# An attention and mixture-of-experts layer: the routed sum split between VectorE and TensorE, and the offset of a token to itself taken from one column

## The diff under test

The routed sum of a pair of token rows was a product and seven multiply-adds for each of two rows of 128, in PSUM, on VectorE. Now one VectorE operation multiplies the pair's sixteen gathered rows by their gates in place, TensorE adds them in PSUM by eight matmuls with the identity, and VectorE adds the base as before. The places move too: the multiplications stand ahead of item 3 (of the next step) and item 11, the sums on TensorE behind items 2 and 11. In both halves, items 14 and 15 have seven distances in place of eight: the eighth, the token's distance to itself, is a constant, whose Gelu is computed once a column, and TensorE reads that column broadcast over 512.

```diff
+            def distances(n):
+                return 7 if n >= 14 else 8
...
                     # GpSimd, route(): gathers
-                            pool.wait_ge(sum_round, 2 * ROUND * (s - first - 1) + ROUND * (j // 2 + 1))
+                            pool.wait_ge(routed_summed, 2 * (s - first - 1) + j // 2 + 1)
...
                             pool.tensor_tensor(
-                                item_buffer(n), windows(par, ty, d0, 8),
-                                s_win[:, par, ty, PAD:PAD + TC].unsqueeze(1).to_broadcast([P, 8, TC]),
+                                item_buffer(n)[:, 0:distances(n)], windows(par, ty, d0, distances(n)),
+                                s_win[:, par, ty, PAD:PAD + TC].unsqueeze(1).to_broadcast([P, distances(n), TC]),
...
                     # ScalarE
-                            u = item_buffer(n)
+                            u = item_buffer(n)[:, 0:distances(n)]
...
+                if half == 0:
+                    act.activation(self_gelu[:, 0:1], rpos[:, D - 1:D], ACT.Gelu)
+                    act.activation(self_gelu[:, 1:2], bdmg_sb[:], ACT.Gelu).then_inc(self_ready, 1)
...
             def vector(dve):
-                def add_routed(t, old, pair):
+                def weigh(t, old, pair):
                     if pair == 0:
                         dve.wait_ge(gates_here, t)
                     for j in (2 * pair, 2 * pair + 1):
                         dve.wait_ge(gathered[j], 16 * TOPK * t)
-                    before = 2 * ROUND * (t - 1) + ROUND * pair
-                    for m in range(2 * TOPK):
-                        j = 2 * pair + m % 2
-                        i = j * TOPK + m // 2
-                        if m < 2:
-                            dve.tensor_scalar(ps_acc[:, j, :], yg[:, i, :], gate_now[:, old, i:i + 1], None,
-                                              ALU.mult).then_inc(sum_round, 1)
-                        else:
-                            dve.wait_ge(sum_round, before + m - 1)
-                            dve.scalar_tensor_tensor(
-                                out=ps_acc[:, j, :], in0=yg[:, i, :], scalar=gate_now[:, old, i:i + 1],
-                                in1=ps_acc[:, j, :], op0=ALU.mult, op1=ALU.add).then_inc(sum_round, 1)
+                    rows = slice(2 * pair * TOPK, (2 * pair + 2) * TOPK)
+                    dve.tensor_tensor(yg[:, rows, :], yg[:, rows, :],
+                                      gate_now[:, old, rows].unsqueeze(2).to_broadcast([P, 2 * TOPK, C]),
+                                      ALU.mult).then_inc(weighed, 1)
+
+                def add_base(t, old, pair):
+                    dve.wait_ge(routed_summed, 2 * (t - 1) + pair + 1)
                     if pair == 0:
                         dve.wait_ge(base_in, 16 * t)
-                    dve.wait_ge(sum_round, before + ROUND - 1)
                     dve.tensor_tensor(acc[:, old, 2 * pair:2 * pair + 2, :], ps_acc[:, 2 * pair:2 * pair + 2, :],
-                                      acc[:, old, 2 * pair:2 * pair + 2, :], ALU.add).then_inc(sum_round, 1)
+                                      acc[:, old, 2 * pair:2 * pair + 2, :], ALU.add).then_inc(acc_added, 1)
...
-                        if half == 1 and "s" in st and n == 7 and some(s - first):
-                            add_routed(s - first, 1 - par, 1)
-                        if half == 1 and "i" in st and n == 15:
-                            add_routed(s - first + 1, par, 0)
+                        if half == 1 and "s" in st and n == 3 and some(s - first):
+                            add_base(s - first, 1 - par, 0)
+                            weigh(s - first, 1 - par, 1)
+                        if half == 1 and "s" in st and n == 11 and some(s - first):
+                            add_base(s - first, 1 - par, 1)
+                        if half == 1 and "i" in st and n == 11:
+                            weigh(s - first + 1, par, 0)
...
             def tensor(pe):
+                def sum_routed(t, pair):
+                    pe.wait_ge(weighed, 2 * (t - 1) + pair + 1)
+                    if some(2 * (t - 1) + pair - 1):
+                        pe.wait_ge(acc_added, 2 * (t - 1) + pair - 1)
+                    picked = yg[:].rearrange("p (j k) c -> p j k c", j=J)
+                    for k in range(TOPK):
+                        last = pe.matmul(ps_acc[:, 2 * pair:2 * pair + 2, :], ident[:],
+                                         picked[:, 2 * pair:2 * pair + 2, k, :],
+                                         start=(k == 0), stop=(k == TOPK - 1))
+                    last.then_inc(routed_summed, 1)
...
                             for d in range(8):
                                 q, g = (d0 + d) % 16 // 4, d % 4
                                 logit = ps_d if ty else ps_l[:, cgrp % 2]
-                                last = pe.matmul(logit[32 * g:32 * g + 32, :], wsel[:, ty, q, :],
-                                                 item_buffer(n)[:, d, :], start=(q == 0), stop=(q == 3))
+                                terms = item_buffer(n)[:, d, :] if d < distances(n) else \
+                                    self_gelu[:, ty:ty + 1].to_broadcast([P, TC])
+                                last = pe.matmul(logit[32 * g:32 * g + 32, :], wsel[:, ty, q, :], terms,
+                                                 start=(q == 0), stop=(q == 3))
                             last.then_inc(item_done, 1)
+                        if half == 1 and "s" in st and n == 2 and some(s - first):
+                            sum_routed(s - first, 1)
+                        if half == 1 and "i" in st and n == 11:
+                            sum_routed(s - first + 1, 0)
```

More of the change, by code:

```diff
@@ L657, in moe_attention_layer @@
         gathered = [sem(f"gathered{j}") for j in range(J)]
-        sum_round, routed_stored = sem("sum_round"), sem("routed_stored")
+        weighed, routed_summed, acc_added = sem("weighed"), sem("routed_summed"), sem("acc_added")
+        routed_stored = sem("routed_stored")
         te_in = sem("te_in")
@@ L691, in moe_attention_layer @@
         te_sb = sb("te_sb", [1, 6 * P], I32)
+        self_gelu = sb("self_gelu", [P, 2])
+        self_ready = sem("self_ready")
         ps_4 = ctx.enter_context(nc.psum_tensor("ps_4", [P, 4, TC], F32))
@@ L708, in attention @@
             chunk0 = (1 - half) * NCH // 2 - it0
-            ROUND = 2 * TOPK + 1
             on_pool = POOL_ITEMS
@@ L838, in store_routed @@
                 def store_routed(t, par):
-                    if some(2 * ROUND * (t - 1)):
-                        sp.wait_ge(sum_round, 2 * ROUND * (t - 1))
+                    if some(2 * (t - 1)):
+                        sp.wait_ge(acc_added, 2 * (t - 1))
                         sp.sem_inc(held, 1)
@@ L979, in bring @@
                     else:
-                        if some(2 * ROUND * (s - first - 1)):
-                            act.wait_ge(sum_round, 2 * ROUND * (s - first - 1))
+                        if some(2 * (s - first - 1)):
+                            act.wait_ge(weighed, 2 * (s - first - 1))
                             act.sem_inc(held, 1)
@@ L1013, in step @@
                                     act.wait_ge(sub_dve, ND * s + dve_of[n])
-                            u = item_buffer(n)
+                            u = item_buffer(n)[:, 0:distances(n)]
                             if n in biased:
-                                for d in range(8):
+                                for d in range(distances(n)):
                                     last = act.activation(u[:, d, :], u[:, d, :], ACT.Gelu,
@@ L1092, in step @@
                             if ty or n in biased:
-                                last = dve.tensor_tensor(item_buffer(n), windows(par, ty, d0, 8),
-                                                         here.unsqueeze(1).to_broadcast([P, 8, TC]), ALU.subtract)
+                                last = dve.tensor_tensor(item_buffer(n)[:, 0:distances(n)],
+                                                         windows(par, ty, d0, distances(n)),
+                                                         here.unsqueeze(1).to_broadcast([P, distances(n), TC]),
+                                                         ALU.subtract)
                             else:
-                                for d in range(8):
+                                for d in range(distances(n)):
                                     last = dve.scalar_tensor_tensor(
@@ L1261, in tensor @@
                 here(first, it0, 0)
+                if half == 0:
+                    pe.wait_ge(self_ready, 1)
                 steps(pe, step)
```

## The program it belongs to

```python
# attention: 16 heads of width 8, bond width 16, horizon delta = 64; x is (8, 1024, 128)
disp_win = _windows(disp, delta)                  # 64 earlier tokens, the last is the token itself
strain = disp_win - disp[:, :, :, None, :]        # so it is 0 for the last of the 64
bond_act = gelu(strain @ W_strain + rel_emb @ W_pos)
damage_act = gelu(strain @ W_dmg + b_dmg)
logits = bond_act @ W_bond - 10.0 * sigmoid(damage_act @ W_dmg_out + b_dmg_out)
weights = softmax(where(cmask, logits, -inf)); out = einsum(weights, val_win) @ W_cproj
# mixture of experts: 160 experts, each token takes the best 8 with gates top_w
top_w, top_idx = top_k(sigmoid(x @ router_w.T + expert_bias), 8)      # then normalized, times 2.5
routed = sum over the 8 of  top_w * (silu(x @ w_gate[e].T) @ w_down[e].T)
x = x + attention(xn) + routed + shared
```

## Baseline

| | before |
|---|---|
| time, median of 3 | 3539.15 us |
| the profiled execution's own time | 3547.54 us |
| its span | 3545.7 us |
| busy: PE, DVE, ACT, POOL | 2462.7, 2789.8, 2505.1, 2329.5 us |
| mean granted TensorE clock | 0.866 |
| chain that ended last, by engine | ACT 22%, DVE 20%, PE 16%, issue 15%, SPq 10% |
| Gelu of 128x4096 without bias (L1023) | 3616 ns a piece, x224 |
| Gelu of 128x4096 with bias (L1021), VectorE's buffers | 3710 ns a piece, x128 |
| GpSimd's subtraction of 128x4096 (L954) | 7984 ns a piece, x128 |

### One profiled run, no edit

One profiled execution on the slowest core, in us unless ns is written; L12 is line 12 of the kernel. 1 busy time (PEld: TensorE's weight loads), 2 busy tenths in 40 slices (PEclk: granted clock), 3 DMA queues, 4 the chain that ended last, 5 costly groups with the idle time before them and its releaser, 6 DMA issues.

```text
span 3545.7 us, 64286 instructions
## 1 busy us (share of the span) xinstructions
PE 2462.7 (69%) x21226; PEld 1194.3 (34%) x21226; DVE 2789.8 (79%) x4286; ACT 2505.1 (71%) x1717; POOL 2329.5 (66%) x1603
## 2 busy tenths in 40 slices
PE   4663567766677767677888886676777676767666
PEld 2441112222222222225667663222222222222224
DVE  6888998888898888873333447999989999999981
ACT  1110898988888888883333335989898988888982
POOL 1221888887888787863434346888787777777760
PEclk9896888888888889879999998888887888888985
DMA  6774122222222222227888883223232222223222
GB/s 246 286 291 149 41 72 83 81 91 82 99 84 81 77 85 85 87 75 223 243 245 243 243 245 107 84 82 94 81 108 77 87 75 85 80 85 90 81 83 75
DMA packets 366243, 435.33 MB, mean 123 GB/s; under 512 B 48673, under 2 KB 282993, under 8 KB 366066
## 3 DMA queue, kind: packets, MB, share of 16 engines
q1 hardware_dynamic: 284658, 278.53, 25.2%
q0 software_dynamic: 57216, 143.22, 12.3%
q10 hardware_dynamic: 24192, 11.02, 1.1%
HBM read 233.83 MB, written 198.77 MB: 122 GB/s over the span
## 4 chain that ended last, share of the span: by engine, by line
ACT 22%; DVE 20%; PE 16%; issue 15%; SPq 10%; DMA 2%; ACTq 0%; DVEq 0%; POOL 0%; POOLq 0%
PE ps L1190 11%; DVE u_dve L1098 8%; DVE u_dve L1093 7%; ACT u_dve L1023 7%; SPq L1297 5%; ACT u_pool L1021 5%; ACT u_dve L1021 4%; SPq L1298 3%; PE ps L1253 3%; SPq L1309 2%; ACT at_sb L1037 2%; DVE mx L1120 2%; DVE ps L1068 1%; ACT L1029 1%; DVE ml L1125 1%
## 5 line engine op out<-in xcount | busy, mean ns | idle before, releaser
L1098 DVE SCALAR_TENSOR_TENSOR u_dve<-s_win,rpos,ps_here 128x512 f32<-128x512 f32 x1792 | 1198.1, 742 | 161.3 <-PE ps L1190 112.4
L1190 PE MATMUL ps<-u_dve,wsel 128*32 128x512 f32 x6144 | 953.5, 749 | 404.4 <-ACT u_dve L1021 207.8
L954 POOL TENSOR_TENSOR u_pool<-s_win 128x4096 f32<-128x4096 f32 x128 | 1021.9, 7984 | 167.7 <-PE ps L1190 162.2
L1023 ACT ACTIVATE u_dve<-u_dve 128x4096 f32<-128x4096 f32 x224 | 810.1, 3616 | 57.4 <-DVE u_dve L1098 57.1
L1093 DVE TENSOR_TENSOR u_dve<-s_win,ps_here 128x4096 f32<-128x4096 f32 x160 | 703.8, 4416 | 62.9 <-PE ps L1190 62.9
L933 POOL DMA_INDIRECT xslot_dram<-xr,slot_now x512 | 497.4, 972 | 146.9 <-issue 145.4
L942 POOL DMA_INDIRECT yg<-yslot_dram,slot_now x512 | 485.7, 949 | 157.9 <-issue 147.0
L1021 ACT ACTIVATE u_dve<-u_dve,bdmg_sb 128x4096 f32<-128x4096 f32 x128 | 474.9, 3710 | 12.2 <-DVE u_dve L1093 11.7
L1021 ACT ACTIVATE u_pool<-u_pool,bdmg_sb 128x4096 f32<-128x4096 f32 x128 | 474.1, 3704 | 0.0
L1190 PEld LDWEIGHTS ps<-u_dve,wsel 128*32 128x32 f32 x6144 | 190.6, 125 | 816.0 <-issue 524.0
L1388 DVE TENSOR_TENSOR u_pool<-u_pool,ps 128x512 f32<-128x512 f32 x168 | 115.6, 688 | 338.3 <-ACT u_pool L1373 338.3
(11 more groups left out here) (144 smaller groups left out, 2929.2 us busy)
## 6 DMA issues: line engine op xcount, KB each, us to landing
band<-band_dram SPq DMA_DIRECT2D x32, 2048.0 KB
xslot_dram<-zero SPq DMA_DIRECT2D x16, 2688.0 KB, 9.1
u_dve<-xslot_dram SPq DMA_DIRECT2D x168, 256.0 KB, 3.5
yslot_dram<-u_dve POOLq DMA_DIRECT2D x168, 256.0 KB, 3.3
band_dram<-ml SPq DMA_DIRECT2D x64, 512.0 KB
u_dve<-in_w_expert SPq DMA_DIRECT2D x336, 64.0 KB, 2.8
s_win<-s_dram SPq DMA_DIRECT2D x64, 288.0 KB
s_dram<-s_sb POOLq DMA_DIRECT2D x16, 1024.0 KB, 4.7
```

Of the source, the lines that this page charges most:

```text
L954: pool.tensor_tensor(item_buffer(n), windows(par, ty, d0, 8), s_win[:, par, ty, PAD:PAD + TC].unsqueeze(1).to_broadcast([P, 8, TC]), ALU.s ...
L1023: act.activation(u, u, ACT.Gelu).then_inc(gelu_done, 1)
L1098: last = dve.scalar_tensor_tensor(out=item_buffer(n)[:, d, :], in0=s_win[:, par, ty, d0 + d + 1:d0 + d + 1 + TC], scalar=rpos[:, d0 + d:d0 ...
L1190: last = pe.matmul(logit[32 * g:32 * g + 32, :], wsel[:, ty, q, :], item_buffer(n)[:, d, :], start=(q == 0), stop=(q == 3))
```

## A guess before measuring

A ring of VectorE (or GpSimd), ScalarE and TensorE, no single engine, was taken to bound the kernel. Gains of 43 us in the second half and 13 in the first gave 3539 - 56 = 3483 us, range 3450 to 3512.

## Measured

The kernel needs nearly the same time, 0.43% less.

The changed kernel takes 3525.29 us (median of 13 runs, 3515.88 to 3537.43) against 3539.59 us before (13 runs): a ratio of 0.9957 (0.9944 to 0.9970), 0.43% or some 15 us faster. I had forecast 3483 us, a gain of 56.

The account below looks back on a forecast made before the run.

Parts of the forecast that it names:

- the multiplication's duration: Second half, VectorE: 32 multiplications of 2048 elements at about 2.2 us each, 71 us together.
- VectorE's relief: Second half: VectorE saves 4.8 us a step, of which some 2.7 us shorten the kernel.
- ScalarE standing level: Second half: with VectorE relieved to about 71 us a step, ScalarE is level at 71, so not all gain arrives.
- my 43 for the second half: Second half: some 2.7 of the 4.8 us a step saved on VectorE, over 16 steps, 43 us.
- the sum's term: Second half, routed sum: 138 us leave VectorE and 71 us come, 67 us less, 4.2 us a step.
- the block before the row maxima: Second half: the 4.6 us VectorE block no longer stands before the row maxima, for which TensorE waits 100.7 us.
- TensorE's sums: Second half: 16 added matmuls a step of 256 columns, 0.31 us each, 5 us a step, held by TensorE's idle 30%.
- stall the ring: Items 2 and 11: TensorE waits for multiplications, runs 2.5 us of sums before Gelu outputs; 3555 us; chance of slower 0.04.
- The seven distances: Items 14 and 15: VectorE saves 0.55 us a second-half step; first half gains 0.8 us a step, 13 us.

## Looking back

### Why the prediction was wrong

The direction was right, the size nearly four times too large: 56 us forecast, 15 measured. What cost most is that the new multiplication stood in GpSimd's way and GpSimd in its: that is worth 30 of the 41 us that are missing.

**The step that failed: the multiplication's duration.** The prediction had no wait between VectorE and GpSimd in it. I reckoned that multiplying 2048 elements takes half of the 4.42 us that a subtraction of 4096 takes, 2.2 us, 71 us for all 32. Alone it takes 2.28 us. But the mean in the changed kernel was 4.50 us, 143.9 us together, more than the multiply-adds that it replaced (137.8), so VectorE was relieved of nothing. The row that I scaled from reads one operand from SBUF and one from PSUM; the new operation reads both from SBUF. While GpSimd's 8.2 us subtraction runs, such an operation stands until that ends, and where it starts first, GpSimd's subtraction takes 10.3 us. With the gates, the other operand, moved to PSUM and the same work in the same places, all multiplications took 2.28 us, also in the midst of a subtraction, and the kernel 3499 us, 30 us better by the ratios. With the gates left in SBUF and the multiplication one item earlier, where GpSimd mostly isn't subtracting, the mean was 2.50 us and the time 3503. Both together leave the second SBUF operand beside a reading GpSimd as the cause. The Trainium skill says this outright ("SBUF — State Buffer", section "Who interferes with whom"): a VectorE instruction with two SBUF inputs contends with a GpSimd instruction that reads SBUF, and whichever starts first holds the shared port for its whole length. This case's trace agrees, by its 8.36 and 10.30 us. The condition could have been read from the program before any run: two SBUF operands on VectorE, and GpSimd at 8 us subtractions for two fifths of the time.

**What VectorE's relief is worth.** I took 2.7 of 4.8 us a step, a bit over half. With 119 us of multiply-adds left out of the kernel before, the time fell by 33 us, 0.28 for one, and part of that may be the place, since this work stood ahead of the row maxima; ScalarE led then, at 90% busy. The prediction named the reason, ScalarE standing level, but not its size. The new sum alone, freed of the wait, brought 18 us, where about 38 of my 43 for the second half were for it. So the 3499 us with the gates in PSUM lie in the forecast range (3450 to 3512) in part by luck: the sum's term was twice too large, and 10 us came that no term held.

**The place.** That the block before the row maxima costs was right, and it was a larger share than I thought: with the old multiply-adds only moved, the kernel was 12 us faster, two thirds of those 18 if the two add, and TensorE's wait for the maxima fell from 100.7 to 64 us. Put the other way round, with the multiplication ahead of item 5 and the sum right before the transposes, the kernel took 3537 us although nearly all of its multiplications were short, and 3535 us with the gates in PSUM.

**TensorE's sums.** I gave them 5 us a step and feared that they stall the ring. They take 7.4, since a matmul has two records and I read the duration of one; and with the gates in PSUM seven eighths of them are worth some 5 us in the whole kernel, within the measurement's width. That fear was unfounded where they stand: in the changed kernel TensorE had no idle time before them. TensorE's time isn't free everywhere: useless matmuls between the band products, 112 us of them in the kernel before, cost 42 us.

**The seven distances.** Forecast 13 us in the first half and about 5 of the second's 43; alone they brought 18 us in both. This was right in sum; how it divides isn't shown, since the first gather of the second half came between 2153 and 2174 us in kernels whose work up to there is the same. It is what keeps the change from being a loss: the new sum alone made the kernel 0.52% slower (1.0039 to 1.0065).

**The sum that the runs give.** Seven distances 18 us, the sum's change without the wait 18, some 9 more when both are in (46), and the wait 30 back: 15 or 16, the measured 15. This is no independent check, as the 9 and the 30 are differences between the same runs; and the 9 can be error, with three ratios of 5 to 6 us either way in them. Open is why, with the gates in SBUF, leaving seven of eight matmuls out of each sum made the kernel 22 us slower: the mean multiplication was longer (4.95 us) and the granted clock in the second half lower (0.82 for 0.88), and these weren't parted. With the gates in PSUM the same omission made it 5 us faster.

### What to carry to other kernels

Before pricing a VectorE operation from a row of another, see that the operands lie in the same memories: two SBUF operands beside a busy GpSimd doubled the mean here, without a trace of waiting, and a broadcast operand of some columns is cheaply put in PSUM. Look at the smallest, median and largest duration of a group and not at its mean; two levels in one shape point to a wait inside the instruction, and the other engine's timeline shows for what. In a ring of engines near balance, don't count on half of what one engine saves: here 119 us of VectorE's work were worth 33 us, the gain of the place included. Look first at what stands ahead of the chain that the others wait for.

### What the runs showed of the hardware that was not expected

GpSimd's issue of an indirect gather also took longer beside the multiplication with two SBUF operands: 28 of 496 took 1.87 to 2.86 us in place of 0.95, each ending 0.81 to 0.84 us after a multiplication, and the mean was 1.04 us. The multiplication was no longer for it (2.28 us). With the gates in PSUM the longest issue took 0.99 us and the mean was 0.946. So every multiplication but the last met a subtraction or an issue of GpSimd.

The granted clock of TensorE in the second half followed neither the time nor TensorE's busy time. It was 0.85 before, and 0.88 with the sums or with useless matmuls added (3525 and 3587 us), but also 0.88 with the multiply-adds left out of the kernel before, where TensorE was busy for 826 of the 1200 us, less than the 834 before. With one matmul a sum it was 0.82 with the gates in SBUF (3549 us) and 0.86 with them in PSUM (3492 us), at 862 us busy both times. Within a step of the kernel at 0.82 it went between its two levels, 1.2 and 2.4 GHz; two stretches of 4 us of it:

```profile
3144.00:3148.00 4.00, 4.00 (x36) 1.39 (x32) 4.00 (x1) 4.00 (x2) 3.86 (x2) 0.50 0.81 318
...
3156.00:3160.00 4.00, 4.00 (x33) 1.12 (x33) 4.00 (x2) 3.38 (x3) 3.69 (x4) 1.00 0.19 49
```

At the low level eight item matmuls took 3.64 us, at the high one 1.92, and the low stretch came behind 3.4 us in which TensorE had nothing to do. Another low stretch 17 us earlier, from 3125.7, also came behind 3.4 idle us.
